# Row sums of causal attention: whole score tiles added on Pool, and projections dealt anew to the units

**Profile.** The page is one execution under the profiler, slowest core; times in us unless marked ns, Lnnn a source line. Parts: engine busy times, 40 slices in busy tenths (PEclk is TensorE's granted clock), DMA queues, the critical chain, the costliest instruction groups (busy, mean ns, idle before and its releaser), DMA issues.

```text
span 2700.3 us, 40685 instructions; the slowest of 8 cores (2691.1 to 2700.3 us)
## 1 busy us (share of the span) xinstructions
PE 2623.3 (97%) x12554; PEld 1169.8 (43%) x12554; DVE 1530.3 (57%) x2257; ACT 1115.3 (41%) x1824; POOL 418.7 (16%) x530
## 2 busy tenths in 40 slices
PE   6999999999999999999999999999999999999999
PEld 2444444444444344444444444444444443444444
DVE  6478459643343746844953963684434447487433
ACT  4432333356667433133233324333666763322411
POOL 3020013111112302101200300230111132030000
PEclk9999999999999999999999999999999999999999
DMA  7835545211001264863784464341100104547444
GB/s 215 241 116 174 184 124 146 32 30 19 17 2 48 79 217 135 253 205 128 226 248 154 133 199 166 115 116 29 32 1 17 48 2 148 183 147 229 167 134 143
DMA packets 75308, 337.74 MB, mean 125 GB/s; under 512 B 8160, under 2 KB 23776, under 8 KB 42336
## 3 DMA queue, kind: packets, MB, share of 16 engines
q1 hardware_dynamic: 60352, 297.07, 35.6%
q0 software_dynamic: 14208, 37.75, 6.2%
q10 hardware_dynamic: 544, 0.32, 0.0%
HBM read 334.85 MB, written 17.04 MB: 130 GB/s over the span
## 4 chain that ended last, share of the span: by engine, by line
PE 87%; DVE 5%; issue 4%; POOL 2%; ACT 1%; DMA 1%; DVEq 0%; ACTq 0%; POOLq 0%; SPq 0%
PE ps L583 31%; PE ps L603 28%; PE ps L666 8%; PE ps L713 5%; PE ps L725 4%; PE ps L662 4%; PE ps L633 3%; DVE wb L1117 1%; PE ps L738 1%; DVE tB L1043 1%; PE ps L741 1%; POOL sqt L1398 1%; DMA xn<-wall 0%; ACT pb L987 0%; DVE tB L1068 0%
## 5 line engine op out<-in xcount | busy, mean ns | idle before, releaser
L1117 DVE SCALAR_TENSOR_TENSOR wb<-ev,oddc,xn 128x512 bf16<-128x512 bf16 x976 | 717.0, 799 | 401.0 <-PE ps L583 278.0
L583 PE MATMUL ps<-xn,wb 128*128 128x512 bf16 x4096 | 890.1, 379 | 13.7 <-DVE wb L1117 8.7
L603 PE MATMUL ps<-arena,wb 128*128 128x512 bf16 x4096 | 893.3, 379 | 0.0
L583 PEld LDWEIGHTS ps<-xn,wb 128*128 128x128 bf16 x4096 | 400.4, 98 | 502.0 <-issue 24.7
L603 PEld LDWEIGHTS ps<-arena,wb 128*128 128x128 bf16 x4096 | 400.6, 98 | 483.1 <-issue 1.1
L886 ACT ACTIVATE arena<-ps,small 128x512 bf16<-128x512 f32 x512 | 350.4, 688 | 517.4 <-PE ps L583 517.2
L987 ACT ACTIVATE pb<-ps,negm 128x512 bf16<-128x512 f32 (+3 forms) x640 | 371.3, 622 | 190.2 <-PE ps L713 186.8
L896 ACT ACTIVATE pb<-ps,b2half 128x512 f32<-128x512 f32 x128 | 87.9, 687 | 530.7 <-PE ps L603 530.7
L666 PE MATMUL ps<-xn,wb 128*128 128x512 bf16 x1024 | 253.4, 382 | 0.9 <-DVE arena L1234 0.6
L1181 DVE TENSOR_TENSOR R<-R,pb 128x512 f32<-128x512 f32 x128 | 90.5, 707 | 253.1 <-ACT pb L896 253.1
L713 PE MATMUL ps<-arena 128*128 128x512 bf16 (+3 forms) x640 | 221.1, 349 | 8.6 <-ACT pb L987 4.6
(11 more groups left out here) (120 smaller groups left out, 1529.9 us busy)
## 6 DMA issues: line engine op xcount, KB each, us to landing
xn<-wall SPq DMA_DIRECT2D x256, 1024.0 KB, 6.3
wb<-wall POOLq DMA_DIRECT2D x16, 1024.0 KB, 9.0
ev<-evd SPq DMA_DIRECT2D x122, 128.0 KB, 6.6
outT<-R POOLq DMA_DIRECT2D x24, 512.0 KB, 7.1
R<-xT SPq DMA_DIRECT2D x16, 512.0 KB, 10.0
R<-xT POOLq DMA_DIRECT2D x16, 512.0 KB, 10.0
outT<-R SPq DMA_DIRECT2D x16, 256.0 KB, 6.2
evd<-sqt ACTq DMA_DIRECT2D x5, 32.0 KB, 1.6
```

The lines of the kernel that those rows point to most:

```text
L583: m = pe.matmul(ps[i][:, :], wt[:, cc * 512 + i * 128: cc * 512 + (i + 1) * 128], xsl(st, cc, n0), start=(cc == 0), stop=(cc == CC - 1))
L603: m = pe.matmul(ps[b][:, :], wt[:, k * 128:(k + 1) * 128], h_act(k // 4 + 8 * (k % 4), nh), start=(k == 0), stop=(k == HC - 1))
L1117: i = dve.scalar_tensor_tensor(wb[n % 3][:, cc * 512:(cc + 1) * 512], even_place(n)[:, :], odd[:, i0 * 8 + cc: i0 * 8 + cc + 1], F[half][: ...
```

**Starting point.**

| what | value |
|---|---|
| time, median of 3 runs | 2700.82 us (2700.41 to 2702.25) |
| the profiled execution's own time | 2701.84 us |
| its span on the slowest core | 2700.3 us (the eight cores 2691.1 to 2700.3) |
| PE busy | 2623.3 us, 97% |
| DVE busy | 1530.3 us, 57% |
| ACT busy | 1115.3 us, 41% |
| POOL busy | 418.7 us, 16% |
| exponentials of the scores (L987) | x640, mean 622 ns |
| chain that ended last | PE 87%, DVE 5%, issue 4%, POOL 2% |

**Task.**

```python
qkv = jnp.einsum('bnc,fc->bnf', xn, w_qkv)
q = q * scale_attn
sim = jnp.einsum('bihd,bjhd->bhij', q, k)
sim = jnp.where(causal_mask, neg, sim)
attn = jax.nn.softmax(sim, axis=-1)
out = jnp.einsum('bhij,bjhd->bihd', attn, v)
return jnp.einsum('bnf,cf->bnc', out, w_out)
```

**Patch.** In the third unit of every head and the fourth unit of all but the last head, Pool now adds the exponentials of the unit's whole tiles (8 or 12) into one float32 tile `rowsum`, tile by tile. VectorE splits that into two bf16 parts, and one "sum" batch on TensorE adds both parts and the four diagonal tiles, with the full matrix of ones, into the bank. The strips and "comb" are gone; the last head's fourth unit sums all its 16 tiles with the full matrix of ones on TensorE. The exponential that reuses a slot of `pb` waits for Pool's add and the PV matmul of the tile in it, where it waited for the row sum. The half groups of projections are dealt otherwise to the units, and the early output projections ("p0") now all follow the projections. `rowsum` shares its memory with the two `ev` tiles that the feed-forward stages use.

```diff
-for _h in range(5, HEADS):
-    LATER += [(kind, _h, nb) for kind in "qk" for nb in range(4)]
-    LATER += [PART0.pop(0) for _ in range((4, 4, 2)[_h - 5])]
-LATER += PART0
-
-HALVES = [(6, 6, 6, 6)] + [(6, 4, 5, 5)] * 5 + [(6, 5, 5, 2), (3, 3, 8, 8)]
+LATER += [(kind, h, nb) for h in range(5, HEADS) for kind in "qk" for nb in range(4)] + PART0
+
+HALVES = [(4, 5, 8, 8)] + [(3, 3, 6, 8)] * 5 + [(3, 3, 5, 7), (2, 3, 8, 8)]
...
-def gathered(qb):
-
-    return qb >= 2
+def added(h, qb):
+
+    return qb == 2 or (qb == 3 and h < HEADS - 1)
...
-            if kt % 4 == 3:
+            if added(h, qb) and kt == 4 * qb + 1:
+                o.items.append(("split", h, qb, ui))
+            if kt % 4 == 3 and (kt >= 4 * qb or not added(h, qb)):
                 o.add(("sum", h, qb, kt // 4, gi, ui), 0.25)
...
-        if gathered(qb):
-            o.items.append(("split", h, qb, ui))
-            o.after(2.5, ("comb", h, qb, ui))
-            o.after(2.5, ("tail", h, qb, ui))
-            o.after(4.5, ("out", h, qb, ui))
-        else:
-            o.items.append(("tail", h, qb, ui))
-            o.after(2.0, ("out", h, qb, ui))
+        o.items.append(("tail", h, qb, ui))
+        o.after(2.0, ("out", h, qb, ui))
...
                     elif what == "sum":
                         _, h, qb, batch, gi, ui = item
...
-                        if batch == 0:
+                        if batch == 0 or added(h, qb):
                             bank_free(5)
+                        if added(h, qb):
+                            pe.wait_ge(g["hi"].sem, g["hi"].at((seq, ui)))
+                            pe.wait_ge(g["lo"].sem, g["lo"].at((seq, ui)))
+                            pe.matmul(ps[5][:, :], onesb[:, :], hi, start=True, stop=False)
+                            pe.matmul(ps[5][:, :], onesb[:, :], lo, start=False, stop=False)
                         for j in range(4):
...
-                            if not gathered(qb):
-                                m = pe.matmul(ps[5][:, w0:512], onesb[:, :], pb[:, p0 + w0:p0 + 512], start=(kt == 0),
-                                              stop=(kt == 4 * qb + 3))
-                            else:
-                                m = pe.matmul(ps[5][32 * j:32 * j + 32, w0:512], onesb[:, 0:32],
-                                              pb[:, p0 + w0:p0 + 512], start=(batch == 0), stop=(batch == qb))
+                            m = pe.matmul(ps[5][:, w0:512], onesb[:, :], pb[:, p0 + w0:p0 + 512],
+                                          start=(kt == 0), stop=(kt == 4 * qb + 3))
...
                         if gi >= 8:
-                            act.wait_ge(g["rs_mm"].sem, g["rs_mm"].at((seq,) + SUM_OF[gi - 8]))
+                            if gi - 8 in ADD_OF:
+                                act.wait_ge(g["rowacc"].sem, g["rowacc"].at((seq, ADD_OF[gi - 8])))
+                                act.wait_ge(g["pv_mm"].sem, g["pv_mm"].at((seq, gi - 8)))
+                            else:
+                                act.wait_ge(g["rs_mm"].sem, g["rs_mm"].at((seq,) + SUM_OF[gi - 8]))
...
                     elif what == "split":
                         _, h, qb, ui = item
-                        dve.wait_ge(g["rs_mm"].sem, g["rs_mm"].at((seq, ui, qb)))
-                        dve.tensor_copy(hi, ps[5][:, :]).then_inc(g["hi"].sem, g["hi"].up((seq, ui)))
+                        dve.wait_ge(g["rowacc"].sem, g["rowacc"].at((seq, LAST_ADD[ui])))
...
+                        dve.tensor_copy(hi, rowsum).then_inc(g["hi"].sem, g["hi"].up((seq, ui)))
...
+                    elif what == "s" and added(item[1], item[2]) and item[3] > 0:
+                        _, h, qb, kt, gi, ui = item
+                        p1, p0 = (gi % 8) * 512, ((gi - 1) % 8) * 512
+                        pool.wait_ge(g["exp"].sem, g["exp"].at((seq, gi)))
+                        if kt == 1:
+                            if held.get("rowsum"):
+                                pool.wait_ge(g["lo"].sem, g["lo"].at(held["rowsum"]))
+                            held["rowsum"] = (seq, ui)
+                            i = pool.tensor_add(rowsum, pb[:, p0:p0 + 512], pb[:, p1:p1 + 512])
+                        else:
+                            pool.wait_ge(g["rowacc"].sem, g["rowacc"].at((seq, gi - 1)))
+                            i = pool.tensor_add(rowsum, rowsum, pb[:, p1:p1 + 512])
+                        i.then_inc(g["rowacc"].sem, g["rowacc"].up((seq, gi)))
```

More of the change, by code:

```diff
@@ L65 @@
     "sq", "musq", "lnv", "rstd", "lt_ev", "odd", "gelu", "w2_ev", "proj_ev", "proj_evd", "nsq", "bnd_mm", "nmask", "nln", "nsqrt", "exp", "b2h",
-    "add", "var", "sub", "xnd", "res", "nmax", "nprod", "nneg", "recip", "hi", "lo", "comb", "take", "oaev", "mask", "tsub", "tok", "lq_ev", "addp", "ope", "resp", "resa", "wbt",
+    "add", "var", "sub", "xnd", "res", "nmax", "nprod", "nneg", "recip", "hi", "lo", "rowacc", "take", "oaev", "mask", "tsub", "tok", "lq_ev", "addp", "ope", "resp", "resa", "wbt",
     "cst", "warm", "mcopy", "subp", "xnp", "sqa", "shi", "slo",
@@ L206, in hurry @@
         self.items += [item for t, item in sorted(self.due, key=lambda d: d[0])
-                       if item[0] in ("comb", "tail") and item[3] == ui]
-        self.due = [d for d in self.due if not (d[1][0] in ("comb", "tail") and d[1][3] == ui)]
+                       if item[0] == "tail" and item[3] == ui]
+        self.due = [d for d in self.due if not (d[1][0] == "tail" and d[1][3] == ui)]
     def add(self, item, time):
@@ L286 @@
 SUM_OF = {i[4]: (i[5], i[3] // 4) for i in SCHED if i[0] == "pv"}
+ADD_OF = {i[4]: i[4] + (i[3] == 0) for i in SCHED if i[0] == "pv" and added(i[1], i[2]) and i[3] < 4 * i[2]}
+LAST_ADD = {i[5]: i[4] for i in SCHED if i[0] == "pv" and added(i[1], i[2]) and i[3] == 4 * i[2] - 1}
 LAST_G = {i[5]: i[4] for i in SCHED if i[0] == "pv"}
@@ L319, in emit @@
         pb = sb("pb", [128, 4096], BF16)
-        ev = [sb(f"ev{i}", [128, 512], BF16) for i in range(2)]
+        evs = sb("evs", [128, 1024], BF16)
+        ev = [evs[:, 512 * i:512 * (i + 1)] for i in range(2)]
+        rowsum = evs[:, :].bitcast(F32)
         tkf = sb("tkf", [128, 128], F32)
@@ L329, in emit @@
         meanf = sb("meanf", [128, 128], F32)
-        partb = sb("partb", [128, 128], BF16)
         tri = sb("tri", [128, 128], BF16)
@@ L436, in even_place @@
         def even_place(n):
-            return ps[even_bank(n)] if even_on_pe(n) else ev[n % 2]
+            return ps[even_bank(n)][:, :] if even_on_pe(n) else ev[n % 2]
         def lt_place(st, seq):
@@ L730, in attn @@
                         _, h, qb, batch, gi, ui = item
-                        if batch == 0:
+                        if ui == len(UNITS) - 1 and batch == qb:
+                            for cc in range(4):
+                                ln_square("f2", seq, 0, cc)
+                        if batch == 0 or added(h, qb):
                             bank_free(5)
+                        if added(h, qb):
[3 more added lines that the diff above has]
+                            pe.matmul(ps[5][:, :], onesb[:, :], lo, start=False, stop=False)
                         for j in range(4):
@@ L954, in attn @@
                         groups += 1
+                    elif what == "sum" and item[3:] == (3, LAST_G[31], 31):
+                        ln_squares("f2", seq, 0, 0, 4)
                     elif what == "tail":
@@ L957, in attn @@
                         rec = tA if ui % 2 == 0 else tB
-                        if ui == len(UNITS) - 1:
-                            ln_squares("f2", seq, 0, 0, 4)
                         if ui >= 2:
                             act.wait_ge(g["oaev"].sem, g["oaev"].at((seq, ui - 2)))
[L962 to L965, removed]
+                        act.wait_ge(g["rs_mm"].sem, g["rs_mm"].at((seq, ui, qb)))
                         act.activation(rec[:, :], ps[5][:, :], AF.Ln).then_inc(g["take"].sem, g["take"].up((seq, ui)))
@@ L988, in attn @@
                                        bias=negm[:, h:h + 1]).then_inc(g["exp"].sem, g["exp"].up((seq, gi)))
-                held["sqt0"] = held["sqt1"] = [("comb", (seq, 31))]
+                held["sqt0"] = held["sqt1"] = [("rs_mm", (seq, 31, 3))]
                 held["tA"] = [("oaev", (seq, 31))]
@@ L1116, in make @@
                     cc = half * 4 + k
-                    i = dve.scalar_tensor_tensor(wb[n % 3][:, cc * 512:(cc + 1) * 512], even_place(n)[:, :],
+                    i = dve.scalar_tensor_tensor(wb[n % 3][:, cc * 512:(cc + 1) * 512], even_place(n),
                                                  odd[:, i0 * 8 + cc: i0 * 8 + cc + 1],
@@ L1285, in attn @@
                         _, h, qb, ui = item
-                        dve.wait_ge(g["rs_mm"].sem, g["rs_mm"].at((seq, ui, qb)))
-                        dve.tensor_copy(hi, ps[5][:, :]).then_inc(g["hi"].sem, g["hi"].up((seq, ui)))
+                        dve.wait_ge(g["rowacc"].sem, g["rowacc"].at((seq, LAST_ADD[ui])))
```

(9 more changed lines are left out.)

**Predicted.** TensorE was taken to bound attention (busy 39.50 of 40 us). Stalls behind Pool's adds, 66 us, less 15 us of row-sum work saved, add 51 us: 2750 us, range 2718 to 2790.

**After the run.** The edit cost 3.5% of the run time.

The changed kernel took 2793.44 and 2794.22 us in two executions, 2700.61 us before: ratio 1.0346, 95% interval 1.0321 to 1.0371. (In some executions, of any of these kernels, the cores of one die or of both show a lower clock and take up to hundreds of microseconds more; those are left out of every comparison, and where the profiled execution was one of them, only the cores of the other die are read.)

The account below looks back on a forecast made before the run.

Parts of the forecast that it names:

- the sign: Whole kernel: slower, at a chance of 0.86, against 0.10 for faster and 0.04 for same.
- the dealing: Projection halves: six of 0.86 us counted before a fourth unit's first diagonal PV; no gain or cost given.
- The waits: Diagonal PV behind Pool's mask: stalls of 1.4 us per third unit, 3.1 per fourth; 33 us a sequence, 66 in all.
- An add: Pool, one 128x512 tile: 1.30 us plus about 0.05 us for the wait on the add before, 1.35 us.
- The lead: Pool's start ahead of TensorE, scores running three tiles ahead less one exponential: about 1.7 us in a fourth unit, 1.5 third.
- The row sums taken from TensorE: Gathered batches of 0.33 us removed, 12.2 us a sequence, less wider diagonals and last head; net about 8, 15 in all.
- The rival of the prediction: Pool's adds keep up with TensorE's tiles (0.86 us), no stall, only removed batches count: 2686 us; faster given 0.10.

**Why the prediction was wrong.**

The main cause of the 93 us is that Pool's chain of adds is slower than TensorE's tiles (an add every 1.30 us, a tile in some 0.9), and that the causal mask of the diagonal tiles stands behind it in Pool's order. With every second add left out the kernel took about 2673 us, 120 us less, and PV's waits for Pool fell from 84.9 to 3.2 us. The prediction (2750 us, at most 2790) had this mechanism and the sign. It failed by what it let a wait cost: the clock was left out, and it is the largest miss. One more term was put at nothing, the dealing, and two were mis-sized:

- **The clock, left out.** The prediction counted a wait at its length. The trace shows that TensorE's granted clock falls to half behind most of the longer waits, for some microseconds in which it is fully busy: after a wait of 2.44 us it was 0.52 from 667.0 to 670.5 (us of the span). With idle time filled by 290 useless matmuls, Pool unchanged, the clock came back to 0.997 to 0.999 and the time fell by 32 us, to about 2761. (The Trainium skill, "TensorE: Matmul & The Clock Gate", section "Why this matters for your kernels", says that an idle gap between bursts of matmuls throws TensorE back to its half clock if it is long enough. The trace agrees with that, with 0.50 to 0.52 behind waits of 3.99 and 2.44 us.)
- **The waits: 66 us predicted, 82 measured** (84.9 less the 3.2 that are left with half of the adds). The forecast was 1.4 us for each third unit and 3.1 for each fourth. An add was put at 1.35 us, of which 0.05 was an allowance without a row for the wait on the add before; it ran 1.165 us and came every 1.30, so the sum of the two was good. The lead was not: Pool was taken to start 1.5 us before the third unit's first PV and 1.7 before the fourth's. In the third unit of the third head it starts its first add at 656.37, PV at 656.35, no lead at all. In the fourth unit two adds came early, but the next waited until 674.11 for its exponential: counted back from there by two adds of 1.30 us the chain starts at 671.51, 0.5 us ahead of PV at 671.96. Hence waits of 2.44 and 3.99 us there. (The Trainium skill, "GPSIMD Engine Reference", section "4.1 Engine selection", advises against Pool for two-input elementwise work, as about half as fast as VectorE; the trace agrees roughly: Pool's add took 1.165 us and VectorE's subtraction on a tile of the same size 0.693 in the median, a ratio of 1.7.)
- **The dealing, taken as neutral.** The prediction used the new dealing of the projections' half groups only to time the diagonal PV, and put its own worth at nothing without a reason. With all sums on TensorE, putting the old dealing back cost about 16 us (2727.5 in one execution, against 2711.9): PV and score matmuls then waited 5.4 us for masks and 9.2 for exponentials, where the new dealing left 2.6 and 2.5, and one stretch of 40 us ran at a clock of 0.96 where it was 1.00. The rest of the 16 us was not traced.
- **The row sums taken from TensorE: 15 us predicted.** With half of Pool's adds, which leaves almost no waits for Pool, the kernel lies 27 us under the one before; less 16 for the dealing some 11 are left, and 3.5 us a sequence of waiting for VectorE's split are already taken off in them. The price of a batch of four 32-column row-sum matmuls was also read short: 0.33 us from its start to the next start leaves out what stands ahead of it. In the kernel before, the matmul in front begins at 708.89 and holds its usual 0.215 us, to 709.105; the batch begins at 709.20, and the next matmul at 709.53: 0.43 us. (With all sums on TensorE at full width and the old dealing the kernel took 27 us more than the one before, 2727.5 us; a sum with 0.43 us a batch gives 26, with 0.33 it gives 34.)

```profile
708.89 0.38 PE L725 MATMUL ps<-pb,arena 128*128 128x512 bf16 x1
```

(The Trainium skill, "TensorEngine Tiling (Array Packing)", section "Key Properties", says that a change of the tiling mode drains TensorE; the 0.1 us ahead of the 32-column batch agrees with that, and no such gap stands ahead of the full-width sum at 655.60 in the kernel after.)

Put together: 2700.6 - 27 (dealing and row sums) + 82 (waits) + 32 (clock) = 2788 us, measured 2793 to 2794. The remaining 5 or 6 us are not accounted for, and the split of the 27 us is a difference between kernels, not additive: beside half of the adds the old dealing cost some 25 us, 18 of them in TensorE's waits for the split, the masks and the exponentials. That the saving came out at 27 us, and not at 15, hid 12 us of what the waits and the clock cost beyond the forecast.

The rival of the prediction was that Pool's adds run as fast as the tiles come (0.86 us), no wait appears and the time ends at 2686 us. They do not run so fast; with half of the adds the waits are all but gone and the time is even lower, 2673 us, but that kernel leaves tiles out of the row sums. The change failed by Pool's rate. Whether it would pay with fewer adds on Pool and the other tiles summed on TensorE, no run shows.

**What to carry to other kernels.**

Before giving per-tile work to a slower engine, compare its period with the tiles' period within the stage, 1.30 against about 0.9 us here, and not its busy share over the span (26%); and look at what else that engine must do in order behind it. Count a wait of TensorE at more than its length: here 82 us of waits cost 32 us more by the clock. Where work stands between dependent tiles, how it is dealt is a term of its own (16 to 25 us here).

**What the runs showed of the hardware.**

Work added to TensorE made the kernel faster: 290 matmuls put into the waits took the mean clock from 0.980 to 0.997 and above, and the time from 2793 to 2761 us. And four matmuls of 32 columns into four strips, listed together with 0.40 us, cost 0.43 us of TensorE between full-width ones: half of the 0.86 us of four full-width matmuls, not a quarter.
